# Moving the second half's row selection into the feed-forward stage, and a weight scaling from GpSimd to VectorE

**Profile.** The page is one execution under the profiler, slowest core; times in us unless marked ns, Lnnn a source line. Parts: engine busy times, 40 slices in busy tenths (PEclk is TensorE's granted clock), DMA queues, the critical chain, the costliest instruction groups (busy, mean ns, idle before and its releaser), DMA issues.

```text
span 233.2 us, 3864 instructions
## 1 busy us (share of the span) xinstructions
PE 213.5 (92%) x1272; PEld 165.5 (71%) x1273; DVE 126.4 (54%) x443; ACT 87.5 (38%) x193; POOL 90.9 (39%) x119
## 2 busy tenths in 40 slices
PE   8999989998999989999899999999999999999820
PEld 7786744344865448789699989999999985666510
DVE  3696894899979969987984959311111111111100
ACT  2777655975002273225332622222222222333300
POOL 8247218181011110264603426444664323455550
PEclk9999999999999999999999999999999999999995
DMA  6768045089992137261432232322322221220000
GB/s 177 212 207 243 29 136 171 22 314 400 412 410 87 45 135 285 89 225 46 121 126 25 24 36 46 51 40 47 56 58 26 31 36 21 27 26 10 4 6 4
DMA packets 17049, 26.04 MB, mean 112 GB/s; under 512 B 4350, under 2 KB 12677, under 8 KB 17030
## 3 DMA queue, kind: packets, MB, share of 16 engines
q1 hardware_dynamic: 11328, 20.14, 24.1%
q0 software_dynamic: 4320, 5.25, 13.0%
q10 hardware_dynamic: 1382, 0.41, 0.9%
HBM read 21.34 MB, written 5.77 MB: 116 GB/s over the span
## 4 chain that ended last, share of the span: by engine, by line
PE 51%; DVE 29%; ACT 6%; issue 6%; POOL 2%; DMA 2%; DVEq 1%; POOLq 0%; ACTq 0%
PE PS L1977 19%; PE PS L2001 10%; PE PS L2007 7%; PE PS L1678 3%; PE PS L2021 3%; DVE stat L1012 3%; DVE hT L1396 3%; PE PS L1963 2%; PE PS L1742 1%; ACT a L801 1%; DVE work L1090 1%; DVE x L1256 1%; DMA out_dram<-a,sidx 1%; DVE mv L1019 1%; DVE work L1076 1%
## 5 line engine op out<-in xcount | busy, mean ns | idle before, releaser
L1977 PE MATMUL PS<-hT,e 128*128 128x128 f32 x480 | 58.9, 276 | 1.2 <-ACT hT L925 1.2
L1977 PEld LDWEIGHTS PS<-hT,e 128*128 128x128 f32 x480 | 56.8, 192 | 2.5 <-ACT hT L925 2.0
L1644 DVE TENSOR_TENSOR hT<-th,PS 128x512 f32<-128x512 f32 x20 | 13.7, 686 | 63.6 <-PE PS L1977 38.1
L1860 PE MATMUL PS<-xnT,e 128*128 128x512 f32 x88 | 39.8, 599 | 3.2 <-DVE hT L1396 2.3
L1860 PEld LDWEIGHTS PS<-xnT,e 128*128 128x128 f32 x88 | 16.1, 190 | 23.8 <-issue 17.3
L2001 PE MATMUL PS<-e,hT 128*128 128x256 f32 x120 | 28.6, 381 | 0.2 <-DVE x L1434 0.2
L2001 PEld LDWEIGHTS PS<-e,hT 128*128 128x128 f32 x120 | 21.7, 190 | 3.1 <-issue 0.8
L604 POOL TENSOR_TENSOR rstd<-veps,nhalf 128x2 f32<-128x2 f32 x12 | 8.7, 729 | 37.3 <-DVE veps L1021 37.3
L674 POOL DMA_INDIRECT out_dram<-a,ids_early x8 | 12.8, 1603 | 26.3 <-DMA out_dram<-a,ids_early 8.8
L1874 PE MATMUL PS<-e,hT 128*128 128x256 f32 x96 | 21.9, 383 | 0.0
L935 ACT ACTIVATE th<-PS 128x512 f32<-128x512 f32 x20 | 11.9, 594 | 22.5 <-PE PS L1977 15.2
(11 more groups left out here) (276 smaller groups left out, 338.2 us busy)
## 6 DMA issues: line engine op xcount, KB each, us to landing
e<-e_in SPq DMA_DIRECT2D x24, 512.0 KB, 8.7
x<-x_in SPq DMA_DIRECT2D x2, 512.0 KB, 6.6
graph_rows<-e SPq DMA_DIRECT2D x4, 256.0 KB, 2.4
out_dram<-x SPq DMA_DIRECT2D x4, 256.0 KB, 2.5
xn_rows<-xn SPq DMA_DIRECT2D x4, 256.0 KB, 2.4
e<-gw_in SPq DMA_DIRECT2D x1, 768.0 KB
e<-uw_in SPq DMA_DIRECT2D x1, 640.0 KB
e<-dw_in SPq DMA_DIRECT2D x1, 640.0 KB
```

The costliest lines, as they stand in the source:

```text
L1644: dve.tensor_tensor(hh[me], th[:, me, :], PS[:, 2 + me, :], ALU.mult).then_inc(gated, 1)
L1860: mm = pe.matmul(PS[:, bank, :], w[:, k, it * P:(it + 1) * P], xnT[:, h, k, :], start=(k == 0), stop=(k == 1))
L1977: mm = pe.matmul(PS[:, bank + q, f * P:(f + 1) * P], w[:, k * F + f * P:k * F + (f + 1) * P], xgT[q][:, k, :], start=(k == 0), stop=(k == 1))
```

**Starting point.**

| what | before |
|---|---|
| median of 3 runs | 234.93 us |
| the profiled execution's own time | 234.93 us |
| its span in the trace | 233.2 us |
| TensorE busy | 213.5 us (92%) |
| VectorE busy | 126.4 us (54%) |
| ScalarE busy | 87.5 us (38%) |
| GpSimd busy | 90.9 us (39%) |
| chain that ended last | PE 51%, DVE 29%, ACT 6%, issue 6% |

**Reference program.**

```python
x = x + tanh(g_xattn[0]) * _L0_xattn_ref(ctx_512, _layernorm(x), W0, a_self0, a_neigh0, b0, W1, a_self1, a_neigh1, b1)
x = x + tanh(g_ffn[0])   * _L0_ffn_ref(_layernorm(x), gate_w, up_w, down_w, gate_s, up_s, down_s)
x = x + tanh(g_xattn[1]) * _L1_xattn_ref(ctx_512, _layernorm(x), Wq, Wk, gamma_raw)
x = x + tanh(g_ffn[1])   * _L1_ffn_ref(_layernorm(x), gate_w, w1, w2, w3)
...
def _L0_ffn_ref(x, gate_w, up_w, down_w, gate_s, up_s, down_s):
    g = einsum('th,ih->ti', xf, gate_w) * gate_s
    u = einsum('th,ih->ti', xf, up_w) * up_s
    hdn = silu(g) * u
    out = einsum('ti,hi->th', hdn, down_w) * down_s
```

**Change tried.** Seven things are done together.

- `hot`, `choice`, `compose` and `index` of the second half (h = 1) move from ahead of the first `turn_ffn` to between the first products of `ffn_up(0, ...)`, and work in banks 6 and 7 of PSUM.
- The `stay_warm` steps between `choice` and `weights` and around the second half's `choice` go; one of 16 products stands ahead of `turn_ffn(0)`.
- `weights` comes ahead of `compose(0)`.
- `scale_down` leaves GpSimd, where it was one product for each of six slices, and becomes one product of 128x1536 on VectorE, ahead of `ffn_up(0, 1)`.
- On GpSimd both `spread` steps come ahead of `gather_rows(2)`.
- Two of the experts' weights are asked for after the first half's `add_graph`, and no longer after the second's.
- `add_graph(2)` follows `ffn_up(0, 2)` on VectorE, `turn_ffn(2)` and `turn_ffn(3)` follow `ffn_up(0, 5)` on TensorE, and `scales` moves ahead of `flag`, with ScalarE's first Silu waiting for it.

```diff
--- before.py
+++ after.py
@@ -373,7 +373,7 @@
         SIM_BANK = (6, 7, 2, 3)
         FLAG_BANK, FLAG_AT = 1, 64
         FFN_TURN_BANK = 6
-        HOT_BANK = (0, 0)
+        HOT_BANK = (0, 6)
 
 
         WARM_UP = 9
@@ -385,11 +385,11 @@
         Y_BANK = 6
 
         PE_ORDER = [("hidden", 0), ("stay_warm", 7, 3), ("hidden", 1), ("feat", 0, 0), ("feat", 0, 1), ("hot", 0), ("mix", 0),
-                    ("stay_warm", 4, 3), ("choice", 0), ("stay_warm", 2, 3), ("compose", 0), ("weights", 0), ("feat", 1, 0), ("queries", 0), ("flag", 0),
-                    ("feat", 1, 1), ("sims", 0), ("sims", 1), ("graph_check", 0), ("hot", 1), ("stay_warm", 6, 6), ("choice", 1),
-                    ("stay_warm", 2, 6), ("compose", 1), ("stay_warm", 2, 6), ("turn_ffn", 0), ("turn_ffn", 1),
-                    ("ffn_up", 0, 0), ("ffn_up", 0, 1), ("ffn_up", 0, 2), ("ffn_up", 0, 3),
-                    ("ffn_up", 0, 4), ("turn_ffn", 2), ("turn_ffn", 3), ("ffn_up", 0, 5), ("ffn_up", 1, 0),
+                    ("stay_warm", 4, 3), ("choice", 0), ("weights", 0), ("compose", 0), ("feat", 1, 0), ("queries", 0), ("flag", 0),
+                    ("feat", 1, 1), ("sims", 0), ("sims", 1), ("graph_check", 0), ("stay_warm", 16, 0),
+                    ("turn_ffn", 0), ("turn_ffn", 1),
+                    ("ffn_up", 0, 0), ("hot", 1), ("ffn_up", 0, 1), ("choice", 1), ("compose", 1), ("ffn_up", 0, 2), ("ffn_up", 0, 3),
+                    ("ffn_up", 0, 4), ("ffn_up", 0, 5), ("turn_ffn", 2), ("turn_ffn", 3), ("ffn_up", 1, 0),
                     ("ffn_down", 0, 0), ("ffn_down", 0, 1), ("ffn_down", 1, 0), ("lost", 0), ("ffn_down", 1, 1), ("ffn_up", 1, 1),
                     ("kept", 0), ("ffn_up", 1, 2), ("ffn_up", 1, 3), ("ffn_up", 1, 4), ("turn_moe", 0), ("turn_moe", 1), ("ffn_up", 1, 5),
                     ("router", 0), ("router", 1), ("ffn_down", 2, 0), ("count", 0), ("ffn_down", 2, 1), ("list", 0),
@@ -404,9 +404,9 @@
         ACT_ORDER = [("hidden", 0), ("sum_x", 0), ("hidden", 1), ("feat", 0, 0), ("sum_ctx", 0), ("gates", 0), ("feat", 0, 1), ("hot", 0),
                      ("mix", 0), ("choice", 0), ("sum_hidden", 0), ("weights", 0), ("sum_x", 1), ("sum_hidden", 1),
                      ("feat", 1, 0), ("queries", 0), ("feat", 1, 1), ("sims", 0), ("sims", 1), ("graph_check", 0),
-                     ("hot", 1), ("choice", 1), ("turn_ffn", 0), ("turn_ffn", 1), ("ffn_up", 0, 0), ("count", 0, 0), ("ffn_up", 0, 1),
+                     ("turn_ffn", 0), ("turn_ffn", 1), ("ffn_up", 0, 0), ("hot", 1), ("count", 0, 0), ("ffn_up", 0, 1), ("choice", 1),
                      ("count", 0, 1), ("ffn_up", 0, 2), ("count", 1, 0), ("ffn_up", 0, 3), ("count", 1, 1), ("ffn_up", 0, 4),
-                     ("sigmoids", 0), ("turn_ffn", 2), ("turn_ffn", 3), ("ffn_up", 0, 5), ("sigmoids", 1),
+                     ("sigmoids", 0), ("ffn_up", 0, 5), ("turn_ffn", 2), ("turn_ffn", 3), ("sigmoids", 1),
                      ("ffn_up", 1, 0), ("attn_scale", 0), ("ffn_up", 1, 1), ("attn_scale", 1), ("ffn_up", 1, 2),
                      ("norm_moe", 0), ("norm_moe", 1), ("ffn_up", 1, 3), ("ffn_up", 1, 4),
                      ("turn_moe", 0), ("turn_moe", 1), ("ffn_up", 1, 5), ("odds", 0),
@@ -415,13 +415,13 @@
                      ("silu", 3), ("scale_y", 1), ("copy_x", 4), ("scale_y", 2), ("silu", 4), ("odds", 1), ("copy_x", 5), ("scale_y", 3),
                      ("silu", 5), ("copy_x", 6), ("scale_y", 4), ("silu", 6), ("copy_x", 7), ("scale_y", 5)]
         DVE_ORDER = [("split_bias", 0), ("hidden_elu", 0), ("hidden_elu", 1), ("top", 0), ("hot", 0), ("feat_elu", 0, 0), ("feat_elu", 0, 1),
-                     ("hidden_elu", 2), ("index", 0), ("hidden_elu", 3), ("top", 1), ("lead", 0), ("hot", 1), ("flag", 0), ("graph_check", 0),
-                     ("add_graph", 0), ("norm_var", 0), ("add_graph", 1), ("norm_var", 1), ("norm_ffn", 0), ("norm_ffn", 1), ("index", 1), ("feat_elu", 1, 0),
-                     ("feat_elu", 1, 1), ("scales", 0), ("spread", 0), ("spread", 1), ("guess", 0),
-                     ("ffn_up", 0, 0), ("guess", 1),
-                     ("ffn_up", 0, 1), ("move", 1, 0), ("move", 1, 1),
-                     ("add_graph", 2), ("norm_var", 2), ("ffn_up", 0, 2), ("add_graph", 3), ("norm_var", 3),
-                     ("ffn_up", 0, 3), ("norm_ffn", 2), ("norm_ffn", 3), ("move", 2, 0),
+                     ("hidden_elu", 2), ("index", 0), ("hidden_elu", 3), ("top", 1), ("lead", 0), ("scales", 0), ("flag", 0), ("graph_check", 0),
+                     ("add_graph", 0), ("norm_var", 0), ("add_graph", 1), ("norm_var", 1), ("norm_ffn", 0), ("norm_ffn", 1), ("feat_elu", 1, 0),
+                     ("feat_elu", 1, 1), ("hot", 1), ("spread", 0), ("spread", 1), ("guess", 0),
+                     ("ffn_up", 0, 0), ("guess", 1), ("scale_down", 0),
+                     ("ffn_up", 0, 1), ("index", 1), ("move", 1, 0), ("move", 1, 1),
+                     ("ffn_up", 0, 2), ("add_graph", 2), ("norm_var", 2), ("add_graph", 3), ("norm_var", 3),
+                     ("ffn_up", 0, 3), ("move", 2, 0), ("norm_ffn", 2), ("norm_ffn", 3),
                      ("ffn_up", 0, 4), ("move", 2, 1), ("ffn_up", 0, 5),
                      ("ffn_down", 0), ("attn_stats", 0), ("keep", 0), ("ffn_up", 1, 0), ("ffn_down", 1), ("attn_stats", 1),
                      ("attn_scale", 0), ("attn", 0), ("ffn_up", 1, 1), ("attn_scale", 1), ("attn_out", 0), ("moe_stats", 0),
@@ -434,8 +434,8 @@
                      ("choices", 2), ("coefs", 0), ("choices", 3), ("gate", 2),
                      ("onehots", 1), ("gate", 3), ("odds", 1), ("ranks", 1), ("gate", 4), ("tokens", 1), ("ids", 1), ("experts", 0),
                      ("gate", 5), ("shares", 1), ("gate", 6), ("coefs", 1)]
-        POOL_ORDER = [("hidden_low", 0), ("hidden_low", 1), ("gather_rows", 0), ("gather_rows", 1), ("norm_var", 0), ("norm_var", 1), ("gather_rows", 2), ("spread", 0), ("spread", 1),
-                      ("gather_rows", 3), ("norm_var", 2), ("norm_var", 3), ("scale_down", 0),
+        POOL_ORDER = [("hidden_low", 0), ("hidden_low", 1), ("gather_rows", 0), ("gather_rows", 1), ("norm_var", 0), ("norm_var", 1), ("spread", 0), ("spread", 1), ("gather_rows", 2),
+                      ("gather_rows", 3), ("norm_var", 2), ("norm_var", 3),
                       ("attn_stats", 0), ("attn_stats", 1), ("moe_stats", 0), ("moe_stats", 1),
                       ("gather", 0), ("gather", 1), ("gather", 2), ("gather", 3), ("attn_stats", 2), ("attn_stats", 3),
                       ("gather", 4), ("gather", 5), ("gather", 6), ("gather", 7), ("moe_stats", 2), ("moe_stats", 3),
@@ -520,8 +520,12 @@
                              feat[:, 2 * b:2 * b + 2, :]).then_inc(feat_stored[b], 16)
             load_down()
             sp.dma_start(rg[:, :, :], rg_in.rearrange("(k p) n -> p k n", p=P)).then_inc(router_loaded, 16)
+            sp.wait_ge(graph_over, HT)
+            for e in range(2):
+                load_expert(e)
+
             sp.wait_ge(graph_over, T)
-            for e in (0, 1, 2, 3, 4, 7):
+            for e in (2, 3, 4, 7):
                 load_expert(e)
             for p, (t, n) in enumerate(PARTS):
                 if p == 2:
@@ -617,15 +621,6 @@
                 pool.wait_ge(h0_exp, 2 * q + 6)
                 pool.tensor_scalar(zq, zq, 1.0, 1.0, ALU.min, ALU.subtract).then_inc(h0_low, 1)
 
-            def scale_down(h):
-
-                pool.wait_ge(gates_tanh, 1)
-                pool.wait_ge(down_loaded, 16 * 3)
-                own(pool.tensor_scalar(dsr[:, :], dsr[:, :], tg[:, 2:3], None, ALU.mult))
-                for it in range(IT):
-                    ins = pool.tensor_tensor(dw[:, it, :], dw[:, it, :], dsr[:, :], ALU.mult)
-                ins.then_inc(dw_scaled, 1)
-
             def gather_rows(b):
 
                 pool.wait_ge(index_ready, b // 2 + 1)
@@ -703,8 +698,6 @@
                     deviations(name, *at)
                 elif name == "hidden_low":
                     hidden_low(*at)
-                elif name == "scale_down":
-                    scale_down(*at)
                 elif name == "spread":
                     spread(*at)
                 elif name == "gather_rows":
@@ -882,7 +875,7 @@
             def ffn_up(h, it):
                 n = h * IT + it
                 if n == 0:
-                    act.wait_ge(gates_tanh, 1)
+                    act.wait_ge(scales_ready, 1)
                     act.activation(warm[:, :], tg[:, 0:1], ACT.Silu)
                 act.wait_ge(ffn_g_done, n + 1)
                 if n >= 2:
@@ -1192,6 +1185,14 @@
                 own(dve.scalar_tensor_tensor(out=sums[:, 4:5], in0=sums[:, 2:3], scalar=sums[:, 3:4], in1=sums[:, 7:8],
                                              op0=ALU.add, op1=ALU.add))
                 dve.tensor_scalar(flag[:, 0:1], sums[:, 4:5], 2.0, 1.0, ALU.add, ALU.min).then_inc(flag_ready, 1)
+
+            def scale_down(h):
+
+                dve.wait_ge(gates_tanh, 1)
```

(10 more changed lines are left out.)

**Predicted.** TensorE (92% busy) and VectorE were taken to limit in turns. Gains and costs left `ffn_up(1, 0)` level, VectorE about 0.5 us ahead in the search and some later TensorE waits removed: about 0.4 us gained, 234.5 us, range 233.0 to 236.2 us.

**Outcome.** Run time went up by 0.72%.

The changed kernel takes 236.61 us (median of 12 runs, 235.26 to 237.67) against 234.88 us before (12 runs, 234.31 to 235.56): a ratio of 1.0072, 95% interval 1.0051 to 1.0093, or 1.7 us. Forecast were 234.5 us and a range of 233.0 to 236.2 us.

What follows compares the result with a forecast made beforehand.

Steps and rivals of the forecast that it cites:

- The early loads: Expert loads beside the second half's gathers: no term in the sum, which had the last gather's rows land near 48 us.
- The sentence on the other side: Down weights or late gathers land 1 to 2 us later beside early expert loads, stalling VectorE before `ffn_up(0, 3)`: about 236.2 us.
- The late row numbers: Second half's row numbers at about 40.3 us instead of 29.50 us, holding `ffn_up(0, 3)` on VectorE until about 49.5 us.
- The yardstick: Start of `ffn_up(1, 0)` on TensorE, put at 53.5 to 54.1 us, level with before.
- An earlier flag: Flag opening the graph step comes about 0.5 us earlier, as `weights` no longer waits behind `compose(0)` and warm products.
- The scaling off GpSimd: Ends interference with VectorE's `move` and normalisation: about 2.7 us back; new VectorE product costs about 2 us in idle time.
- The selection inside `ffn_up`: Second half's `hot`, `choice`, `compose` inside `ffn_up`, with a wait for ScalarE's copy, cost TensorE 1.3 to 1.7 us.

**Why the prediction was wrong.**

- **Main cause.** VectorE has to add the gathered rows of the second half before it can go on, and it stood still for 2.96 us in front of that add in the changed kernel. Two parts of the change made those rows late: their row numbers are computed 11.7 us later (at 41.23 us), and 3 MB of expert weights are now loaded in the same stretch (DMA engines 0.94 busy from 35 to 47 us, 0.31 before). With both parts put back the kernel took 232.26 us; with only the early loads kept 235.20 us, with only the late selection kept 235.34 us, with both 236.61 us. Together they cost 4.4 us, and the rest of the change gains 2.7 us (ratio 0.9883). By the traces about 0.7 us of the difference to the kernel before (0.67 of 1.50 us at the last products) was there before any changed step ran; what it comes from is not shown.

- **The early loads were left as a risk and priced at nothing in the sum: the step that failed.** The sum took it that a gather's rows land about 2 us after its instruction ends (46 and 48 us). That held without the loads: 1.8 us with the loads put back, 1.8 and 1.9 us in two other kernels. Beside the loads two gathers landed 5.0 and 5.2 us after that end. Counted from its start the same gather took 7.65 us with the early loads and 4.38 us without them, another 6.80 us with and 3.59 us without: 3.2 to 3.3 us for the loads. In the changed kernel the first rows were usable 6.5 us after their numbers, and 3.8 us with the loads put back. The sentence on the other side named this way, put 1 to 2 us on it and gave 236.2 us; the measured 236.61 us lies beyond it. It should have had a term in the sum: the diff shows the loads being issued before the gathers, and the trace before shows what a burst of such loads does to the DMA engines (329 GB/s and a share of 0.91 from 47 to 52 us).

  The Trainium skill, page DMA: Bandwidth & Descriptors, section Queues, rings and completion order, says that an engine takes turns between its queues packet by packet. A gather would by that slip in between the loads. The traces agree so far: with only the early loads kept, the 48 packets of the first gather moved between 42.08 and 43.04 us, and 93 packets of the loads in the 1.2 us around them. The delay lies ahead of the first packet: it came 3.2 us after the end of the gather's instruction (38.85 us), and 0.7 us after it with both parts put back (39.30 and 40.01 us). What held it there was not resolved.

- **The late row numbers: right in kind, too small in time.** The prediction had them at about 40.3 us and the last rows near 48 us, and held `ffn_up(0, 3)` on VectorE until 49.5 us. Without the loads that is nearly what happened (numbers at 40.67 us, last add at 48.44 us, `ffn_up(0, 3)` at 49.99 us). With them `ffn_up(0, 3)` ran at 51.74 us. TensorE's waits in this stretch, about 2 us before, were to shrink; the two that are left are 1.72 and 1.10 us, 2.8 us together.

- **The yardstick.** The sum was built on the start of `ffn_up(1, 0)` on TensorE, put at 53.5 to 54.1 us, level with before; it came at 56.50 us. But the end of the kernel moved with another start, that of the search for the similarity thresholds on VectorE. In six of the eight kernels the last products start 166.6 to 166.7 us after it, in the two others 167.0 and 167.3 us. Counted from the second group of `hidden` products near the kernel's start, `ffn_up(1, 0)` came 2.07 us later in the changed kernel, the search 0.86 us and the last products 0.83 us. With both parts put back `ffn_up(1, 0)` was still 1.07 us later than before, while the search came 1.30 us and the last products 1.01 us earlier (in an execution whose clock had fallen for a while). The prediction had the search about 0.5 us earlier.

- **An earlier flag: wrong.** The prediction let the flag come 0.5 us earlier, as `weights` no longer waited behind `compose(0)`. But `compose(0)` now waited behind `weights`, and VectorE's list had its reader, `index(0)`, ahead of the maximum and the check that lead to the flag. VectorE stood 0.74 us there. The flag came 0.15 us later, counted from the second group of `hidden` products. With `index(0)` moved behind one piece of ready work the kernel took 235.68 us, 0.9 us less. Only the writer's side of the swap had been followed, not its reader's. The measured time is 2.1 us above the forecast; the loads put back alone gained 1.3 us and this wait removed alone 0.9 us, which together would be about that, though no run removed both.

- **The scaling off GpSimd: right.** Forecast was 2.7 us back on VectorE and a product of about 2 us that falls in idle time. Alone, on the kernel before, it brought the search 2.9 us forward and the time to 232.52 us (ratio 0.9883). The product took 1.76 us, the small operations 0.16 us each instead of about 0.65 us. The Trainium skill, page SBUF — State Buffer, section Who interferes with whom, says that a VectorE instruction with two SBUF inputs and a GpSimd instruction that reads SBUF hold each other up, as do single-source VectorE operations in a two-port mode. The trace agrees: beside GpSimd's chain of products of 0.72 us each, VectorE's operations on 128x4 elements took 0.64 to 0.69 us.

- **The selection inside `ffn_up`: its price on TensorE was about right and did not matter.** The three steps took 0.61, 0.34 and 0.35 us and one wait of 0.37 us, 1.7 us in all. What counted was VectorE's wait for the rows.

**What to carry to other kernels.**

Work moved later to fill an engine is judged by its consumer: follow the result through the DMA to the instruction that reads it, and count from there. A bulk load that is issued earlier is not free when small gathers with a waiting reader come behind it: each landed about 3 us later here. Keep them apart in time, or issue the gathers so early that their reader comes late anyway (on the kernel before with the scaling moved, where two of the four gathers leave that early, the same loads cost about 0.7 us, within the scatter, and 2.8 us in the changed kernel with its selection put back). Before a sum is built on the start of a step, check in the trace that the end of the kernel moves with it. And when a bundle measures close to nothing, take it apart: one of its parts was worth 2.7 us, and two others hid that.

**What the runs showed of the hardware.**

- An indirect DMA on GpSimd, 1.0 us when alone, took 2.46 us when VectorE was in the product of 128x1536 with two inputs in SBUF: it ran from 39.15 to 41.61 us, and the product ended at 40.73 us, 0.88 us before it. In the kernel with the scaling moved alone it took 1.80 us, from 39.55 to 41.35 us, and the product ended at 40.47 us, again 0.88 us before. Two more kernels show 2.51 and 1.80 us and the same 0.88 us. So the gather waited for the product to end, as far as four equal distances show it. GpSimd's timeline of the kernel with the scaling moved alone:

```profile
39.55 1.80 POOL L626 DMA_INDIRECT e<-graph_rows,gix  x1 [0.31 <-issue]
```

- Six loads of 512 KB on one queue put off the first packet of a gather on another: it came 3.2 us after the end of the gather's instruction in four cases (two kernels), 2.3 us for the first one of the changed kernel, whose loads ran out near 46 us, and 0.7 us with no load beside it. Once it began, a gather's 128 KB moved in 1.0 to 1.3 us in those four cases, and in 0.8 us without loads.
- The view of issues and landings gave 2.8 to 3.0 us for every gather of the changed kernel, while the chain of waits gave 4.38 us for one of them and its reader started 5.5 us after the issue. Completion marks are missing in that trace; trust the reader and the packets.
- The profiled execution of the kernel with both parts put back took 234.03 us, its four others 231.97 to 232.29 us. The granted clock there was 0.57 from 33 to 36 us, right after TensorE had been idle for 0.46, 0.28 and 0.78 us between 29 and 32 us. The levels are 1.2 and 2.4 GHz. In the kernel with only the early loads kept TensorE was idle for 0.28 and 0.78 us there and the clock stayed at 1.00; whether the further 0.46 us was the cause, one profile does not show. The stretch in that trace:

```profile
33.00:36.00 3.00, 3.00 (x6) 1.21 (x5) 2.90 (x13) 0.73 (x3) 0.69 (x1) 0.57 0.81 229
```
